# First expert stage started after six of eight routed batches, with the last batches' routing placed among its first tiles

### What is the reference?

```python
def ffn(x, Wg, W1, W2):
    xt = x.reshape(B * T, D)
    probs = softmax(xt @ Wg)
    topw, topi = top_k(probs, 2)
    topw = topw / sum(topw, axis=-1, keepdims=True)
    combine = sum(one_hot(topi, E) * topw[..., None], axis=1)
    h = relu(einsum('nd,edf->enf', xt, W1))
    y = einsum('enf,efd->end', h, W2)
    return einsum('ne,end->nd', combine, y).reshape(B, T, D)

x = x + 0.5 * ffn(layernorm(x), Wg, W1, W2)
x = x + attention(layernorm(x), W_qkv, b_qkv, W_out, b_out)   # 16 heads of 16
x = x + 0.5 * ffn(layernorm(x), Wg, W1, W2)
```

### Which lines change?

The first layer's stage gets two phases as well. The first phase's tables cover 32 full tiles and are made from six batches; the expert stage is started when those six batches' sends have landed. The seventh batch's route stands after the tables, its sends ahead of GpSimd's first addition; the eighth batch's choice, ranks, slots, sends, the second tables and the padding stand in hooks among the first 24 tiles. The split of the second weight matrices is moved into the first five batches. The additions to spare rows are made ahead of routing in the first layer, and SyncE waits for them before its first tile load in both layers; the clearing of `qst` moves ahead of GpSimd's addition 12, counted from 0. The eighth-batch buffer `xn0[3]` is moved out of the memory of the weight ring. The assertion that guards the 32 full tiles goes from seven batches to six. Left out of the diff below: the three phase semaphores, now shared by both phases and waited for by turn, and that assertion.

```diff
--- before.py
+++ after.py
@@ -273,9 +275,10 @@
         npr = Norm("pr")
         x0 = Expert("x0", xT_flat, scratch)
         x1 = Expert("x1", xn_flat, vs_flat)
-        r0.phases = [Phase("r0_all", B, 0, TILES, False, (2, 0), (attn_flat, osb_flat))]
-        r1.phases = [Phase("r1_whole", B - 1, 0, WHOLE, True, (7, 2 * G4), (x_spare, xn_flat[:, 2 * D:])),
-                     Phase("r1_rest", B, WHOLE, TILES, False, (4, 2 * G4), (x_spare, xn_flat[:, 2 * D:]))]
+        r0.phases = [Phase(r0, 1, B - 2, 0, WHOLE, True, (5, 0), (attn_flat, osb_flat)),
+                     Phase(r0, 2, B, WHOLE, TILES, False, (5, 2 * G4), (attn_flat, osb_flat))]
+        r1.phases = [Phase(r1, 1, B - 1, 0, WHOLE, True, (7, 2 * G4), (x_spare, xn_flat[:, 2 * D:])),
+                     Phase(r1, 2, B, WHOLE, TILES, False, (4, 2 * G4), (x_spare, xn_flat[:, 2 * D:]))]
         s_spare = sem("spare_tile_written")
...
             return bank + (2 * (b % 2) if r is r0 else 0), at
 
         def rank_place(r, b):
-            return (5, 0) if r is r1 and b == B - 1 else r.rank_at
+            if b == B - 1:
+                return (5, 0) if r is r1 else (5, 4 * G4)
+            return r.rank_at
 
...
             if ph.whole:
+                step(nc.vector.memset(aside[:, c], 0.0))
                 nc.vector.tensor_copy(row_tab[:, c], rowf[32:64, :]).then_inc(ph.tabs, 1)
...
         HOOKED = 24
+        PADS_FROM = HOOKED - 5
 
         def expert_engines(q, r):
             STEPS = NT + 4
             xsT, ysb = q.xsT, q.ysb_rows
             early, late = r.phases[0], r.phases[-1]
-            split = early is not late
 
             def steps(eng, body, between=None):
-                first = HOOKED if split else 8
+                first = HOOKED
                 for i in range(first):
                     if between is not None:
                         between(eng, i)
...
             def sp(eng, between=None):
-                if split:
-                    for b in (B - 3, B - 2):
-                        all_sent(eng, r, b)
-                    eng.wait_ge(early.tabs, 1)
-                else:
-                    pads(eng, r, range(0, E // 2))
-                    all_rows_sent(eng)
+                for b in (early.batches - 2, early.batches - 1):
+                    all_sent(eng, r, b)
+                for add in q.add:
+                    eng.wait_ge(add, 16)
+                eng.wait_ge(early.tabs, early.turn)
 
...
-                        if split and isinstance(i, int) and i < 3:
+                        if q is x1 and isinstance(i, int) and i < 3:
                             eng.wait_ge(s_pv, 8 * NU - (2 if i < 2 else 0))
...
             def act(eng, between=None):
-                if not split:
-                    pads(eng, r, range(E // 2, E))
                 if q is x0:
...
-            def pool(eng, total, between=None):
+            def pool_spare(eng, total, rows):
                 for n, add in enumerate(q.add):
                     if n >= 2:
                         eng.wait_ge(q.add[n - 2], 16)
                         apart(eng)
                     nc.gpsimd.indirect_dma_start(
                         out=total[:, :], out_offset=bass.IndirectOffsetOnAxis(ap=spare_idx[:, n % 2:n % 2 + 1], axis=0),
-                        in_=x[:, n % 2, :], in_offset=None, compute_op=ALU.add).then_inc(add, 16)
+                        in_=rows, in_offset=None, compute_op=ALU.add).then_inc(add, 16)
+
+            def pool(eng, total, between=None):
...
+                eng.wait_ge(early.done, early.turn)
                 for j in range(NT):
                     if between is not None:
                         between(eng, j)
-                    if split and j == late.first:
-                        eng.wait_ge(late.done, 1)
-                        eng.wait_ge(s_res, 16 * B)
+                    if j == late.first:
+                        eng.wait_ge(late.done, late.turn)
+                        if q is x1:
+                            eng.wait_ge(s_res, 16 * B)
                     own = q.add[j % 4]
...
+        def sp_between0(eng, i):
+            if PADS_FROM <= i < PADS_FROM + E // 2:
+                pads(eng, r0, (i - PADS_FROM,))
+            if i == HOOKED:
+                e0[5](eng)
+
+        def pe_between0(eng, i):
+            if i == 1:
+                pe_ranks(eng, r0, B - 1)
+            if i == 4:
+                pe_total(eng, r0, r0.phases[1])
+
+        def act_between0(eng, i):
+            if i == 1:
+                act_route(eng, r0, B - 1)
+            if PADS_FROM <= i < PADS_FROM + E // 2:
+                pads(eng, r0, (E // 2 + i - PADS_FROM,))
+
+        def dve_between0(eng, i):
+            b = B - 1
+            if i == 0:
+                dve_top2(eng, r0, b)
+                dve_onehots(eng, r0, b)
+                dve_counts(eng, r0, b)
+            if i == 2:
+                dve_weights(eng, r0, b, xnb(b))
+                dve_slots(eng, r0, b)
+            if i == 5:
+                dve_tile_counts(eng, r0, r0.phases[1])
+            if i == 6:
+                dve_tile_places(eng, r0, r0.phases[1])
+            if i == 7:
+                dve_tile_done(eng, r0, r0.phases[1])
+                nc.vector.memset(cum[:, 0, :], 0.0).then_inc(s_dve0, 1)
+
+        def pool_between0(eng, j):
+            if j < TPB:
+                pool_send_tile(eng, r0, B - 1, xnb(B - 1), j)
+            if j == 12:
+                nc.gpsimd.memset(qst[:].bitcast(F32), 0.0).then_inc(s_qzero, 1)
...
+        FETCHES = ((), (2,), (3,), (4, 5), (6, 7), (), ())
+        SPLITS = ((), (), (2, 3), (4, 5), (6, 7), (), ())
+
...
+            if g < 2:
+                dve_w2_low(eng, g)
             if ahead is not None:
                 dve_route0_copy(eng, ahead)
+            for e in SPLITS[g]:
+                dve_w2_low(eng, e)
...
-            act_w2_high(eng, g)
+            for e in FETCHES[g]:
+                act_w2_load(eng, e)
+            if g < 2:
+                act_w2_high(eng, g)
             if g + 2 < B:
                 act_route0_copy(eng, g + 2)
+            for e in SPLITS[g]:
+                act_w2_high(eng, e)
 
...
             eng.wait_ge(s_spare, 16)
-            e0[0](eng)
+            e0[0](eng, sp_between0)
...
+            eng.wait_ge(s_dve0, NCONST)
+            e0[6](eng, x1_dram, pad_rows[:, 0:D])
+            for g in range(B - 1):
                 pool_route0(eng, g)
 
-            eng.wait_ge(x0.xT, 1)
-            nc.gpsimd.memset(qst[:].bitcast(F32), 0.0).then_inc(s_qzero, 1)
             for n in range(3):
                 eng.wait_ge(s_x1_put[n], 16 * ((B - n + 2) // 3))
-            e0[4](eng, x1_dram)
+            e0[4](eng, x1_dram, pool_between0)
...
             eng.wait_ge(s_res, 16 * (B - 1))
+            e1[6](eng, out, x[:, 0, :])
             e1[4](eng, out, pool_between)
...
-            for g in range(B):
+            for g in range(B - 1):
                 act_route0(eng, g)
-            e0[2](eng)
+            e0[2](eng, act_between0)
...
+            for g in range(B - 1):
                 pe_route0(eng, g)
-            pe_total(eng, r0, r0.phases[0])
-            e0[1](eng)
+                if g == B - 3:
+                    pe_total(eng, r0, r0.phases[0])
+            e0[1](eng, pe_between0)
...
-            for g in range(B):
+            for g in range(B - 1):
                 dve_route0(eng, g)
-            dve_tables(eng, r0, r0.phases[0])
-            nc.vector.memset(cum[:, 0, :], 0.0).then_inc(s_dve0, 1)
-            e0[3](eng)
+                if g == B - 3:
+                    dve_tables(eng, r0, r0.phases[0])
+            e0[3](eng, dve_between0)
```

More of the change, by code:

```diff
@@ L51, in macaron_kernel @@
     WHOLE = 4 * E
-    assert WHOLE <= 2 * TPB * (B - 1) - (E - 1)
+    assert WHOLE <= 2 * TPB * (B - 2) - (E - 1)
     ASIDE = 2 + TILES - 2 * T
@@ L123, in macaron_kernel @@
         xs = flat[:, 0:4 * DX].rearrange("p (r d) -> p r d", r=4)
+        xn0[3] = flat[:, 4 * DX:4 * DX + TPB * DX].rearrange("p (i d) -> p i d", d=DX)
         attn_flat = attn[:].rearrange("p a q n -> p (a q n)")
@@ L235, in __init__ @@
                 self.pad_ready = sem(n + "_pad_rows_ready")
+                self.total = sem(n + "_phase_totals")
+                self.tabs = sem(n + "_phase_tables_ready")
+                self.done = sem(n + "_phase_earlier_experts_counted")
         class Phase:
-            def __init__(self, n, batches, first, last, whole, at, room):
+            def __init__(self, r, turn, batches, first, last, whole, at, room):
+                self.total, self.tabs, self.done, self.turn = r.total, r.tabs, r.done, turn
                 self.batches, self.first, self.last, self.whole, self.total_at = batches, first, last, whole, at
@@ L246, in __init__ @@
                 self.lep = small[:, 0:self.tiles * E].rearrange("p (j e) -> p j e", e=E)
-                self.total = sem(n + "_totals")
-                self.tabs = sem(n + "_tables_ready")
```

(42 more changed lines are left out.)

### What did one profiled run look like?

One profiled execution on the slowest core, in us unless ns is written; L12 is line 12 of the kernel. 1 busy time (PEld: TensorE's weight loads), 2 busy tenths in 40 slices (PEclk: granted clock), 3 DMA queues, 4 the chain that ended last, 5 costly groups with the idle time before them and its releaser, 6 DMA issues.

```text
span 1278.6 us, 27680 instructions
## 1 busy us (share of the span) xinstructions
PE 1137.5 (89%) x7546; PEld 882.6 (69%) x7547; DVE 783.4 (61%) x2277; ACT 532.7 (42%) x1017; POOL 417.5 (33%) x324
## 2 busy tenths in 40 slices
PE   5550999999985899999999999999998999899997
PEld 4450899999984445556565655556554599899997
DVE  6774344444445877787877778777874357344443
ACT  2110222222233066665656666666665522222221
POOL 3785554444441101030210303021020435543454
PEclk9999999999996799999999999999998999999999
DMA  7746999999965855354464535445313688988995
GB/s 259 228 150 241 243 240 230 232 229 225 229 137 106 180 76 115 63 131 84 85 133 84 134 66 134 67 102 116 67 35 149 179 205 224 255 233 222 231 230 117
DMA packets 139797, 206.71 MB, mean 162 GB/s; under 512 B 18480, under 2 KB 77872, under 8 KB 139056
## 3 DMA queue, kind: packets, MB, share of 16 engines
q1 hardware_dynamic: 105552, 158.29, 47.2%
q0 software_dynamic: 27744, 36.72, 15.2%
q10 hardware_dynamic: 6400, 10.51, 2.8%
HBM read 139.01 MB, written 68.32 MB: 162 GB/s over the span
## 4 chain that ended last, share of the span: by engine, by line
PE 69%; DVE 10%; ACT 6%; issue 5%; POOL 5%; DMA 3%; ACTq 1%; SPq 1%; POOLq 0%; DVEq 0%
PE ps L692 19%; PE ps L704 15%; PE ps L1002 8%; PE ps L1022 7%; PE ps L966 7%; DVE mx L991 4%; POOL xs_lists L495 4%; PE ps L867 3%; ACT probs L1009 2%; PE ps L682 2%; PE ps L1068 2%; PE ps L394 2%; ACT scratch L840 2%; PE ps L874 1%; DVE stats L323 1%
## 5 line engine op out<-in xcount | busy, mean ns | idle before, releaser
L991 DVE TENSOR_REDUCE mx<-ps 128x1 f32<-128x512 f32 x512 | 332.9, 683 | 115.7 <-PE ps L966 115.1
L1009 ACT ACTIVATE probs<-ps 128x512 f32<-128x512 f32 x512 | 293.3, 602 | 199.0 <-PE ps L1002 192.2
L735 DVE SCALAR_TENSOR_TENSOR hidT_l<-ps,hidT_h 128x512 fp32r<-128x512 f32 x142 | 98.2, 691 | 240.6 <-ACT hidT_h L726 240.4
L966 PE MATMUL ps<-kst,qst 128*128 128x512 f32 x512 | 231.4, 461 | 9.7 <-DVE mx L991 5.1
L1002 PE MATMUL ps<-qst,kst 128*128 128x512 f32 x512 | 217.7, 428 | 7.7 <-ACT probs L1009 6.5
L704 PE MATMUL ps<-w2h,hidT_h 128*128 x568 | 171.9, 303 | 2.2 <-DVE hidT_l L735 2.0
L726 ACT ACTIVATE hidT_h<-ps 128x512 fp32r<-128x512 f32 x142 | 84.9, 598 | 205.3 <-PE ps L692 205.3
L357 POOL TENSOR_TENSOR rstd<-veps,mhalf 128x4 f32<-128x4 f32 x24 | 25.3, 1055 | 420.6 <-DVE veps L332 420.5
L704 PE MATMUL ps<-w2h,hidT_l 128*128 x568 | 160.4, 282 | 0.0
L704 PE MATMUL ps<-kst,hidT_h 128*128 x568 | 160.2, 282 | 0.0
L790 POOL DMA_INDIRECT out<-vs,tidx x71 | 110.6, 1558 | 145.4 <-DMA out<-vs,tidx 75.3
(11 more groups left out here) (181 smaller groups left out, 1378.4 us busy)
## 6 DMA issues: line engine op xcount, KB each, us to landing
probs<-in_L_ffn_W SPq DMA_DIRECT2D x142, 512.0 KB, 4.5
parts<-xs_lists SPq DMA_DIRECT2D x142, 130.0 KB, 3.7
qst<-qk_parts SPq DMA_DIRECT2D x96, 128.0 KB, 4.4
kst<-qk_parts SPq DMA_DIRECT2D x90, 128.0 KB, 5.7
qk_parts<-parts SPq DMA_DIRECT2D x28, 256.0 KB, 2.0
qk_parts<-part SPq DMA_DIRECT2D x28, 256.0 KB, 2.1
x<-in_L_attn_X SPq DMA_DIRECT2D x8, 512.0 KB, 4.3
scratch<-in_L_ffn_W ACTq DMA_DIRECT2D x8, 512.0 KB, 4.9
```

Source lines behind the costliest of these rows:

```text
L735: nc.vector.scalar_tensor_tensor(hidT_l[:, w, :], ps[:, 2 + w, :], 0.0, hidT_h[:, w, :].bitcast(F32), ALU.max, ALU.subtract).then_inc(q.lo ...
L966: nc.tensor.matmul(ps[:, max_bank(U, s), :], qst[:, ubuf(U), pair, qt * P:(qt + 1) * P], kst[:, ubuf(U), 2 * pair + par, :], start=True, s ...
L991: nc.vector.tensor_reduce(mx[:, U % 2, col:col + 1], ps[:, max_bank(U, s), :], AXX, ALU.max).then_inc(s_red, 1)
L1009: nc.scalar.activation(probs[:, (32 * U + s) % PSLOTS, :], ps[:, 4 + s % 2, :], ACT.Exp, scale=LOGIT_SCALE).then_inc(s_exp, 1)
```

### What were the times without the change?

| quantity | before |
|---|---|
| median of 3 runs | 1281.31 us (1279.07 to 1282.0) |
| profiled execution, its own time | 1280.73 us |
| profiled execution, span | 1278.6 us |
| TensorE busy | 1137.5 us (89%) |
| TensorE weight load busy | 882.6 us (69%) |
| VectorE busy | 783.4 us (61%) |
| ScalarE busy | 532.7 us (42%) |
| GpSimd busy | 417.5 us (33%) |
| mean granted TensorE clock | 0.974 of full speed |
| HBM traffic | 207 MB, 162 GB/s over the span |

### What was predicted before the run?

The prediction took the kernel to be bound by the routing ahead of the first expert stage, with GpSimd sending without a rest. Its terms, -26 + 9 + 3 + 4 = -10, led from 1281.3 to 1271 us, range 1260 to 1279.

### Did it help?

Run time stayed within half a per cent, down by 0.2%.

| quantity | before | after |
|---|---|---|
| median of 20 runs | 1278.75 us (1275.86 to 1282.25) | 1275.81 us (1273.56 to 1278.96) |
| profiled execution, its own time | 1280.73 us | 1274.14 us |
| profiled execution, span | 1278.6 us | 1272.4 us |
| TensorE busy | 1137.5 us (89%) | 1141.0 us (90%) |
| GpSimd busy | 417.5 us (33%) | 412.6 us (32%) |

The change makes the kernel faster by 2.9 us: the ratio of after to before is 0.998, with a 95% interval of 0.9971 to 0.9989. Terms read from the two traces therefore add up to some 6 us, not to 2.9. The first three of these 20 executions of before, from which the forecast counted, have a median of 1281.31 us, 2.6 us above that of all 20.

The account below looks back on a forecast made before the run.

Parts of the forecast that it names:

- The first load waits for six batches, minus 26 us: First expert stage's start: waiting for six batches alone, the first load stands near 100 us, 26 us earlier.
- Store, sends and padding compete with the tiles' loads, plus 9 us: First expert stage: low-part store, two batches' sends and padding compete with tiles' weight loads for DMA, costing 9 us.
- VectorE's hooks among the first tiles, plus 3 us: First stage, tiles 2 to 7: hooks of 2 to 3 us each delay a low part or two, costing 3 us.
- The second stage's wait for the spare additions, plus 4 us: Second stage's start: SyncE waits for the last spare addition, first row load from 1002.14 to near 1010, costing 4 us.

### Why the forecast of 1271 us was too low

The median went from 1278.75 to 1275.81 us, a ratio of 0.998 (0.9971 to 0.9989), where 10 us were forecast. The direction was right, the size three times too large. **The main cause: the change brings the first expert stage's first hidden-layer matmul forward by 13.1 us, from 131.94 to 118.83, and a wait that the same change puts ahead of the second expert stage gives the larger part back. With that wait alone removed the changed kernel takes 1268.95 us, 6.9 us less, so that the gain would be 10 us and not 3; with that wait alone added, the kernel before takes 8.3 us more, 1287.21 us.** The start came forward by no more than 13 us because a 4 MB store in the DMA queues holds it, worth another 8.0 us, and because the sends came 4 us late. The forecast had both losses in it, at 9 and 4 us. What it missed by 7 us is some 4 us at the first stage's start (17 us forecast, load and store together, 13.1 measured) and some 3 us at the second's (4 forecast, 6.9 measured). That 1271 us lies 4.8 us under the measured 1275.81 and not 7 is luck: it was counted from 1281.3 us, and before's median over 20 executions is 1278.75.

- **The first load waits for six batches, minus 26 us.** Right in kind, 3 us too large. The first row load moved from 125.70 to 102.51, by 23.2 us. The forecast took the sixth batch's last send at its old time, 94.97 us; after the change it is issued at 98.95. GpSimd waited longer there for VectorE's slots, the places in the lists that a send needs. The chain of waits for GpSimd's sends between 20 and 118 us, before and then after (us in total, times, longest):

```profile
POOL xs_lists L495 <- DVE slot L481: 6.9, 3, 4.7
```
```profile
POOL xs_lists L500 <- DVE slot L486: 16.0, 5, 6.2
```

  The 6.2 us of after belong to the seventh batch, whose slots stand behind the tables and are off the path; the other 9.8 us delay the six batches that count, against 6.9 us before, so this accounts for 2.9 of the 4.0 us. The moved weight splits, two experts in one batch, stand in VectorE's order there, and the spare additions ahead of the first sends. Which of them did it was not tried.

- **Store, sends and padding compete with the tiles' loads, plus 9 us.** The mechanism is shown. The 4 MB store is issued 0.6 us ahead of the first row load, and the rows are used 13.5 us after the load's issue, where it was 2.3 us. With half the store it was 7.5 us and the kernel took 1270.48 us; with the store in eight pieces over the first 24 tiles it was 2.2 us and the kernel took 1267.82 us, 8.0 us less than with the store in one piece. The size was about right too, 8.0 us by that run and 11.2 us in the wait for the first rows, but its form was another than forecast: a delay of the start, not starved loads in the loop. In the loop of after TensorE waited for rows once, 1.0 us.

  Part of this store seems to have been paid in the kernel before as well. There the last send went out at 116.70 while the store was under way, and the first tile load followed 9.0 us later; after the change it is 3.6 us. No run moved the store in the kernel before. From the last send that counts to the first hidden-layer matmul it is 15.2 us before, 19.9 us after, and 11.1 us with the store spread (99.37 to 110.51). By these figures about half of the 8 us that spreading the store brings is new with the change.

  The Trainium skill's page "DMA: Bandwidth & Descriptors", section "Queues, rings and completion order", states that each DMA engine takes turns between its queues packet by packet. The trace agrees, and its single packets show why turns did not help the small load. The store is 128 packets of 32768 bytes, about 1.25 us each; the first tile's rows are 128 packets of 1040 bytes. By 106.9 us, when the first packet of rows starts, 63 of the store's have started. The other 65 and the first half of the rows then go out in turn, about 16 of the one kind and 16 of the other in each round (from 107.5, 109.0, 110.0 and 111.5 us). The rest of the rows, but for one packet, have started by 115.0, after the last of the store. A turn was one packet, and the store's carried 32 times the bytes. With half the store there are again 128 packets of it, of 16384 bytes, and the rows waited 7.5 us. With the store in eight pieces its packets are of 4096 bytes, and ScalarE's queue holds 7408 packets in place of 6400; but that run also took the store away from the start, so it doesn't say what smaller packets alone would bring.

- **VectorE's hooks among the first tiles, plus 3 us.** About right in size, by what is measured; the cause is not shown. In the trace of after the first stage, from its first hidden-layer matmul to its end, is 248.0 us, 0.7 us longer than before, and TensorE waited for VectorE's low parts once, 0.8 us. But that trace is the short one. The four others of kernels with these hooks have 250.1 us (second wait removed), 250.5 (store spread), 251.1 (half the store) and 251.2 (second wait removed and store spread), and the two without hooks, before and before with the wait added, have 247.3 and 247.0. So the stage is usually 3 to 4 us longer; the waits for low parts are 0.7 to 1.5 us of it. No run took the hooks away, and later sends and padding stand in the same stage. With the store spread the eighth batch's hook also holds the start: TensorE waits 3.14 us for VectorE ahead of the second tile.

- **The second stage's wait for the spare additions, plus 4 us.** The wait was seen, with its mechanism, and mis-sized; this is the step that failed most: 4 us forecast, 6.9 us measured when it is taken away and 8.3 us when it is added alone. The forecast had the first load move from 1002.14 to about 1010 and priced that at half. In the traces the path from the attention's last value matmuls to the first hidden-layer matmul grew from 3.4 to 8.6 us, by 5.2 us (by 3.8 us, from 1009.58 to 1016.80, with the wait added to the kernel before): TensorE stood still for rows, 3.31 and 2.04 us. The wait also takes TensorE's clock down: over the 5 us that hold the first hidden-layer matmuls the granted clock is 0.50, the 1.2 GHz level, and 16 of them take 3.62 us in place of 1.95. Without the wait the granted clock there is 1.00 and they take 1.95 us. These 1.7 us aren't found again at the end, as the stage from there to the last tile takes 259.0 us with and without the wait. So the traces show 4 to 5 us of the 6.9 and 8.3, and the rest stays open. The Trainium skill's page "TensorE: Matmul & The Clock Gate", section "Part 1: The HAM clock gate (the "warmup" mystery)", has the engine at either 1.2 or 2.4 GHz by its recent activity; for these 16 matmuls the trace agrees.

- **The sum.** The forecast was -26 + 9 + 3 + 4 = -10. In the profiled pair: the first hidden-layer matmul -13.1, the stage's length +0.7, the way through the attention +0.4, the second stage's start +5.2, its loop +0.6, together -6.2 us. The medians say -2.9, since the profiled execution of before was 2.0 us above its median and that of after 1.7 us below. Much of the difference fits the short first stage in the trace of after: with the mean of the other four, 250.7 us against 247.1 for the two without hooks, and the wait at 6.9 us, it is -13.1 + 3.6 + 6.9 = -2.6 us. That is a reckoning from single traces and not a test.

### What carries over to other kernels?

When a stage is moved forward into a stretch in which an engine stood idle, look at what the DMA queues did in that stretch: a bulk store that was issued at the stage's start and was partly hidden there now stands ahead of the first tile's small, urgent load, and in pieces over the loop it no longer holds the start (8.0 us here). Look at the sizes of the packets too: in turns of a packet each, 1 KB rows wait behind 32 KB rows. A wait added to code that two stages share has to be priced in both: in the first stage the additions had been issued 80 us ahead of the load that waits for them, and in the second it decided the start, 880 us away from the change's purpose. Test such a wait by itself in the kernel before; it showed 8.3 us where the whole change showed 2.9.

### What was not expected of the hardware?

A row load of 130 KB, on another engine's queue and 0.6 us behind a 4 MB store, came 13.5 us after its issue, when the store had landed (12.9 us); with 2 MB of store it was 7.5 us and 7.6 us. The small load did share the DMA engines with the store, in turn, from 106.9 us on, but packet against packet, 1040 bytes against 32768, so that half of it was still to come when the store's last packet started at 112.5.
